# Attention scores from stacked high and low parts in one float32r product, with the eight batches written out

## What was changed

Each key and each query is split into a part rounded to float32r (high) and the rest (low). The 128 rows of one product now hold, for one head of 32 rows, high, low, high, low keys against high, high, low, low queries. Keys are split by POOL during the scan and stored to DRAM as two tensors; queries are split by ACT and DVE after their projection and go through DRAM too. For each batch, POOL copies four tiles of keys and one of queries from f32 to float32r. The products write 362 columns, one of them shared by both halves. The staging places become three for values and four for keys; key and value buffers move, the key tiles are four single ones; the weights of the next product are loaded later. The loop over the batches is written out.

```diff
-        KX = [at(2888 * e, KD, S) for e in range(2)]
-        QBX = [at(12664, KD, 4, L), at(9600, KD, 4, L)]
+        KZ = [at(2892 * m, 4 * S, dt=F32R) for m in range(KD)]
+        QZ = [at(11568 + 1600 * e, 4 * KD * L, dt=F32R) for e in range(2)]
+        KIN, QIN = [beside(25344 + 2888 * j, 4 * S) for j in range(2)], beside(31120, 4 * KD * L)
...
         def xbatches(eng, turn):
 
-            turn(0, None, 1, 0)
-            with eng.Fori(0, B // 2 - 1) as two:
-                turn(two * 2 + 1, two * 2, two * 2 + 2, 1)
-                turn(two * 2 + 2, two * 2 + 1, two * 2 + 3, 0)
-            turn(B - 1, B - 2, None, 1)
+            for b in range(B):
+                turn(b, b - 1 if b else None, b + 1 if b + 1 < B else None, b % 2)
             turn(None, B - 1, None, 0)
...
                 if i < 2 * KD:
-                    first = i // 2 * S + i % 2 * SH
-                    sp.dma_start(kx_dram[b, :, first:first + SH], kv_stage(g)[:, 0:SH]).then_inc(s_kv[g % 6], 16)
+                    first, n = i % 2 * SH, key(g)
+                    sp.dma_start(kx_dram[b * KD + i // 2, :, first:first + SH], KRAW[n % 4]).then_inc(s_kst[n % 4], 16)
+                    sp.wait_ge(k_split, 2 * n + 2)
+                    sp.dma_start(kl_dram[b * KD + i // 2, :, first:first + SH], KLO[n % 4]).then_inc(s_kst[n % 4], 16)
...
+            def load_keys(b, m):
+                n = KD * b + m
+                if n >= 2:
+                    sp.wait_ge(converted, 5 * ((n - 2) // KD) + KEY_TURN[(n - 2) % KD])
+                for s in range(4):
+                    src = (kx_dram, kl_dram)[s % 2][n, :, :]
+                    sp.dma_start(KIN[n % 2][s * DH:(s + 1) * DH, :].rearrange("d (j s) -> d j s", j=4),
+                                 src.rearrange("(j d) s -> d j s", d=DH)).then_inc(s_kin[n % 2], 16)
+
+            def load_queries(b):
+                if b:
+                    sp.wait_ge(converted, 5 * b - 2)
+                for s in range(4):
+                    src = (q_dram, ql_dram)[s // 2]
+                    sp.dma_start(QIN[s * DH:(s + 1) * DH, :].rearrange("d (h q) -> d h q", q=L),
+                                 src[:, :, :, b * L:(b + 1) * L].rearrange("d j m q -> d (j m) q")).then_inc(s_qin, 16)
...
             def scores(b, h, e):
 
                 pe.wait_ge(x_free, b * H1 + (h + 1))
+                m, j = h // 4, h % 4
+                if j == 0:
+                    pe.wait_ge(converted, b * 5 + max(3, KEY_TURN[m]))
                 for half in range(2):
-                    last = pe.matmul(PS[0:L, 2 * (h % 2) + half, 0:SH], QBX[e][:, h // 4, h % 4, :],
-                                     KX[e][:, h // 4, half * SH:(half + 1) * SH], start=True, stop=True)
+                    last = pe.matmul(PS[0:L, 2 * (h % 2) + half, 0:SH + 1], QZ[e][:, (j * KD + m) * L:(j * KD + m + 1) * L],
+                                     KZ[m][:, j * S + half * (SH - 1):j * S + half * (SH - 1) + SH + 1], start=True, stop=True)
                 last.then_inc(x_full, 1)
...
+            for n in range(B * 2 * KD):
+                g = n // (2 * KD) * NKV + n % (2 * KD)
+                pool.wait_ge(kv_ev, g + 1)
...
+                pool.tensor_copy(KHI[n % 2], KRAW[n % 4]).then_inc(k_split, 1)
...
+                pool.tensor_tensor(KLO[n % 4], KRAW[n % 4], KHI[n % 2], ALU.subtract).then_inc(k_split, 1)
...
             def xattn_pool(b, prev, nxt, e):
-                if b is not None:
-                    if not isinstance(b, int) or b:
-                        pool.wait_ge(x_free, b * H1 - (H1 - 2))
-                    for s in range(4):
-                        rows = slice(s * DH, (s + 1) * DH)
-                        pool.tensor_copy(QBX[e][rows, :, s, :], QX[rows, :, bass.ds(b * L, L)]).then_inc(qbx, 1)
+                for m in range(KD):
+                    pool.wait_ge(x_full, b * H1 + 4 * (m + 1))
+                    convert_keys(nxt, m)
+                    if m == 1:
+                        convert_queries(nxt, 1 - e)
```

More of the change, by code:

```diff
@@ L159, in program @@
         BCS = at(19648, T, rows=2 * N)
-        ALOG, AA, KEEP, INV, TINY = (at(20448 + 64 * j, KD, N) for j in range(5))
+        ALOG, AA, KEEP, INV, TINY = (at(36672 + 64 * j, KD, N) for j in range(5))
         sm = at(20800, 8, rows=N)
@@ L176, in program @@
         xkw, xvw = at(33600, KC, D), at(33600 + KC * D, KC, D)
-        STG = [SQ[:, :, :].rearrange("p k t -> p (k t)")[:, D * j:D * (j + 1)] for j in range(6)]
+        VSTG, KRAW = ([SQ[:, :, :].rearrange("p k t -> p (k t)")[:, first + n * j:first + n * (j + 1)] for j in range(places)]
+                      for first, n, places in ((0, D, 3), (3 * D, SH, 4)))
+        KHI = [at(19200 + 362 * j, SH, dt=F32R) for j in range(2)]
+        KLO = [beside(first, SH) for first in (36992, 37353, 37714, 40832)]
         LATE_STG = [at(6400 + D * j, D) for j in range(6)]
-        kx_dram = nc.dram_tensor("keys", [B, P, KD * S], F32).ap()
+        kx_dram, kl_dram = (nc.dram_tensor(name, [B * KD, P, S], F32).ap() for name in ("keys", "keys_low"))
+        q_dram, ql_dram = (nc.dram_tensor(name, [DH, 4, KD, T], F32).ap() for name in ("queries", "queries_low"))
         vx_dram = nc.dram_tensor("values", [B, P, SJ * D], F32).ap()
-        s_x, s_consts, s_wa, s_dw = sem("x_loaded"), sem("consts_loaded"), sem("gate_weights_loaded"), sem("delta_w_loaded")
+        s_x, s_consts, s_wa, s_dw = sem("x_loaded_then_keys_stored"), sem("consts_loaded"), sem("gate_weights_loaded"), sem("delta_w_loaded_then_queries_stored")
         s_rows_out, s_bc = sem("bc_rows_stored"), [sem(f"bc_loaded_{e}") for e in range(4)]
-        s_kv, kv_full, kv_ev = [sem(f"kv_stored_{j}") for j in range(6)], sem("kv_bank_full"), sem("kv_bank_read")
-        gate_pe, gate_act, setup = sem("gate_product"), sem("gate_act"), sem("setup_dve")
+        s_vst, s_kst = [sem(f"values_stored_{j}") for j in range(3)], [sem(f"keys_stored_then_loaded_{j}") for j in range(3)] + [s_x]
+        keys_before = [0, 0, 0, 16]
+        k_split, kv_full, kv_ev = sem("keys_split"), sem("kv_bank_full"), sem("kv_bank_read")
+        gate_pe, gate_act, setup = sem("gate_product"), sem("gate_act"), sem("setup_dve_then_queries_low")
         dve = Count(sem("dve_done"))
         proj, proj_ev = sem("projected"), sem("projection_read")
-        sp_dve, sp_act = sem("softplus_dve"), sem("softplus_act")
+        sp_dve, sp_act = sem("softplus_dve"), sem("softplus_act_then_queries_high")
         ad_ready, ad_free = sem("decay_ready"), sem("decay_read")
@@ L219, in kv_bank, with key, value, value_stage @@
             return (4 + g) % 8 if g < 8 else 4 + g % 4
[L221 to L227, removed]
+        def key(g):
+            return g // NKV * 2 * KD + g % NKV
+        def value(g):
+            return g // NKV * SJ + g % NKV - 2 * KD
+        def value_stage(g):
+            return VSTG[value(g) % 3] if g < ALL_KV - LATE else LATE_STG[g - (ALL_KV - LATE)]
+        def values_stored(n, j):
+            return 16 * len(range(j, n, 3))
+        def keys_stored(n, j):
+            return keys_before[j] + 32 * len(range(j, n, 4))
         def sp_step(m):
@@ L372, in batches3 @@
             turn(None, None, B - 1, 1)
-        xqw, VT = at(9600, KD, D), at(11648, KD, L)
-        KX = [at(2888 * e, KD, S) for e in range(2)]
-        QX = at(5776, KD, T)
-        QBX = [at(12664, KD, 4, L), at(9600, KD, 4, L)]
+        xqw, VT = at(18166, KD, D), at(20566, KD, L)
+        KZ = [at(2892 * m, 4 * S, dt=F32R) for m in range(KD)]
+        QZ = [at(11568 + 1600 * e, 4 * KD * L, dt=F32R) for e in range(2)]
+        KIN, QIN = [beside(25344 + 2888 * j, 4 * S) for j in range(2)], beside(31120, 4 * KD * L)
+        QX, QXL = (beside(first, KD * T).rearrange("p (k t) -> p k t", k=KD) for first in (32720, 35920))
+        QXH = [at(24038 + 400 * j, HALF, dt=F32R) for j in range(3)]
         AO2 = at(14966, KD, T)
@@ L381, in program @@
         PTX = [Rf[:, 0:4 * SJ * L].rearrange("p (j q) -> p j q", q=L), at(18166, 4 * SJ, L)]
-        RT16, RB, HEADS = at(12160, L, rows=H1), at(12260, KD, L), at(41266, KD, P, rows=H1)
-        VX = [at(24576 + 3072 * e, SJ, D) for e in range(2)]
-        w1x, w2x = at(30720, KD, 2 * D), at(34816, 2 * KD, D)
+        RT16, RB, HEADS = at(39888, L, rows=H1), at(39988, KD, L), at(41266, KD, P, rows=H1)
+        VX = [at(first, SJ, D) for first in (20966, 32720)]
+        w1x, w2x = at(25344, KD, 2 * D), at(35792, 2 * KD, D)
         SX = [at(41778 + 48 * e, 3, H1, rows=L) for e in range(2)]
@@ L388, in program, with score_halves @@
         ptx_act = sem("xprobs_read_act")
-        qx_read, qbx = sem("qx_read"), sem("qx_copied")
+        qx_read, converted = sem("qx_read"), sem("operands_converted")
+        qx_high, highs_before = sp_act, 3 * KD
+        qx_low, lows_before = setup, 5
+        s_qst, stored_before = s_dw, 16
+        KEY_TURN = (1, 2, 4, 5)
+        def score_halves(i):
```

(122 more changed lines are left out.)

10 lines of the change are left out of this document (4 added, 6 removed).

## The program it belongs to

```python
def _L1_xattn_ref(x, y, Wq, bq, Wk, bk, Wv, bv, W1, b1, W2, b2):
    NUM_HEADS = 16                       # HEAD_DIM = 512 // 16 = 32
    q = (x @ Wq + bq).reshape(B, N, NUM_HEADS, HEAD_DIM)     # N = 100
    k = (y @ Wk + bk).reshape(B, M, NUM_HEADS, HEAD_DIM)     # M = 722
    v = (y @ Wv + bv).reshape(B, M, NUM_HEADS, HEAD_DIM)
    scores = jnp.einsum('bnhd,bmhd->bhnm', q, k) * scale
    attn = jax.nn.softmax(scores, axis=-1)
    out = jnp.einsum('bhnm,bmhd->bnhd', attn, v).reshape(B, N, IMAGE_DIM)
    h = jax.nn.relu(out @ W1 + b1)
    return h @ W2 + b2
```

## Where the time went without the edit

| what | value |
|---|---|
| time, median of 3 runs | 2314.04 us (2312.53 to 2314.12) |
| the profiled execution, its own time | 2309.97 us |
| span of its profile | 2308.4 us |
| mean granted TensorE clock | 0.953 |
| PE busy | 2060.7 us, 89% |
| DVE busy | 1493.0 us, 65% |
| ACT busy | 864.5 us, 37% |
| POOL busy | 105.1 us, 5% |
| bytes moved by DMA | 301.39 MB |

### One profiled run, no edit

One profiled execution on the slowest core, in us unless ns is written; L12 is line 12 of the kernel. 1 busy time (PEld: TensorE's weight loads), 2 busy tenths in 40 slices (PEclk: granted clock), 3 DMA queues, 4 the chain that ended last, 5 costly groups with the idle time before them and its releaser, 6 DMA issues.

```text
span 2308.4 us, 27121 instructions
## 1 busy us (share of the span) xinstructions
PE 2060.7 (89%) x9777; PEld 1351.1 (59%) x9777; DVE 1493.0 (65%) x2013; ACT 864.5 (37%) x1362; POOL 105.1 (5%) x166
## 2 busy tenths in 40 slices
PE   5999999999998798999999988987888888969997
PEld 3555555556565697777777745845555555534443
DVE  2899998776767448999997335534555551056664
ACT  2533333211120237888886213313444442021221
POOL 0000000110101030000001100001000000000000
PEclk9999999999999799999999997589999999979998
DMA  5556653623223138999996200040211200300000
GB/s 188 190 169 174 189 171 102 241 89 122 85 93 128 40 108 313 362 360 361 361 360 255 91 0 1 0 175 1 103 52 51 96 7 1 150 0 5 10 5 11
DMA packets 89051, 301.39 MB, mean 131 GB/s; under 512 B 11352, under 2 KB 30540, under 8 KB 70412
## 3 DMA queue, kind: packets, MB, share of 16 engines
q1 hardware_dynamic: 80620, 276.48, 33.4%
q0 software_dynamic: 8352, 23.87, 3.2%
HBM read 252.50 MB, written 47.81 MB: 130 GB/s over the span
## 4 chain that ended last, share of the span: by engine, by line
PE 69%; DVE 13%; issue 10%; ACT 5%; POOL 1%; DMA 1%; SPq 0%; ACTq 0%; DVEq 0%
PE PS L963 7%; PE PS L1063 6%; PE PS L836 6%; PE PS L745 5%; PE PS L756 4%; PE PS L859 3%; PE PS L1080 3%; DVE ARENA L1584 3%; PE PS L840 3%; DVE ARENA L1568 2%; PE PS L975 2%; PE PS L1035 2%; PE PS L890 2%; PE PS L1042 2%; PE PS L935 2%
## 5 line engine op out<-in xcount | busy, mean ns | idle before, releaser
L1754 DVE TENSOR_TENSOR SPLIT<-REST,SPLIT 128x1024 fp32r<-128x1024 f32 x244 | 295.1, 1224 | 32.3 <-ACT SPLIT L1214 20.2
L1214 ACT ACTIVATE SPLIT<-REST 128x1024 fp32r<-128x1024 f32 x244 | 256.1, 1059 | 60.5 <-PE PS L863 37.4
L1947 DVE TENSOR_REDUCE ARENA<-PS 100x1 f32<-100x722 f32 x128 | 116.4, 909 | 166.0 <-PE PS L963 165.5
L963 PE MATMUL PS<-ARENA 128*100 128x361 f32 x512 | 191.1, 498 | 5.0 <-issue 4.7
L1342 ACT ACTIVATE SQ<-PS,ARENA 100x722 f32<-100x722 f32 x128 | 110.4, 863 | 211.7 <-DVE ARENA L1947 211.7
L836 PE MATMUL PS<-SPLIT 128*128 128x512 f32 x640 | 172.9, 392 | 1.5 <-issue 1.5
L1063 PE MATMUL PS<-ARENA 128*128 128x512 f32 (+1 forms) x336 | 137.0, 569 | 0.7 <-ACT ARENA L1400 0.7
L836 PEld LDWEIGHTS PS<-SPLIT 128*128 128x128 f32 x640 | 121.2, 190 | 27.0 <-issue 1.8
L745 PE MATMUL PS<-ARENA 128*100 128x361 f32 x384 | 124.3, 475 | 4.9 <-ACT ARENA L1175 4.9
L679 PE MATMUL PS<-ARENA 128*128 128x512 f32 (+1 forms) x288 | 128.5, 592 | 0.0
L674 PE MATMUL PS<-ARENA 128*128 128x361 f32 x384 | 123.2, 466 | 0.0
(11 more groups left out here) (290 smaller groups left out, 3536.6 us busy)
## 6 DMA issues: line engine op xcount, KB each, us to landing
REST<-in_wcr SPq DMA_DIRECT2D x120, 1024.0 KB, 5.5
ARENA<-bc_rows SPq DMA_DIRECT2D x32, 800.0 KB, 5.7
ARENA<-in_ctxT SPq DMA_DIRECT2D x16, 1083.0 KB, 9.9
keys<-SQ SPq DMA_DIRECT2D x64, 180.5 KB, 6.0
ARENA<-keys SPq DMA_DIRECT2D x8, 1444.0 KB
ARENA<-values SPq DMA_DIRECT2D x8, 1280.0 KB
values<-SQ SPq DMA_DIRECT2D x35, 256.0 KB, 6.2
ARENA<-in_wf POOLq DMA_DIRECT2D x33, 256.0 KB, 3.3
```

The costliest lines, as they stand in the source:

```text
L963: last = pe.matmul(PS[0:L, 2 * (h % 2) + half, 0:SH], QBX[e][:, h // 4, h % 4, :], KX[e][:, h // 4, half * SH:(half + 1) * SH], start=True ...
L1214: act.activation(CHW[c % 4].rearrange("p j o -> p (j o)"), CR[slot][:, c % 2 * CW:(c % 2 + 1) * CW], ACT.Copy).then_inc(ck_high, 1)
L1754: v.tensor_tensor(CLW[c % 4].rearrange("p j o -> p (j o)"), CR[slot][:, c % 2 * CW:(c % 2 + 1) * CW], CHW[c % 4].rearrange("p j o -> p (j ...
```

## A guess before measuring

With PE relieved, the attention was taken to be bound by the chain of a pair of heads, DVE's 22.7 us a batch the floor. 2314 - 104 (attention) + 10 (preparation) = 2220 us, range 2175 to 2275.

## Measured

The edit cost 2.8% of the run time.

The changed kernel takes 2377.42 us (median of 4, 2372.76 to 2384.35) against 2313.28 us before: ratio 1.0283, 95% interval 1.0254 to 1.0311. It is slower by 64 us. The profiled execution has a span of 2377.1 us, 68.7 us more than before.

A forecast was written before the change was run, and what follows sets the result against it.

The forecast's parts named there:

- the preparation: Before the attention: queries' way through DRAM about 4 us, scan stage's new work about 6 us, together 10 us added.
- the price of the scan stage's new work: Scan stage, DVE busy 137 of 140 us: key splits on POOL, fewer staging places and stores cost about 6 us.
- the time of a batch: Sixteen-head attention: a batch falls from 44.0 to about 31 us, so eight batches save 104 us.
- The 6 us: Scan stage: forecast cost of key splits on POOL, fewer staging places and stores behind them in the sync queue.
- The attention: score products: Score products on PE: 0.19 us each, 6.1 us a batch instead of 23.9, so PE falls to about 18.6 us.
- The attention: transfers: Attention loads: from 3.0 to about 8.2 MB a batch, some 21 us in packets as large, plus 3 us for waits.
- The attention: the chain of a pair: Attention, scores through copies for two heads: sets the pace at 28 us a batch, with DVE's 22.7 us as floor.
- The rival with the clock: Attention: emptier PE loses its clock, 18.6 us become 37, batch returns to 44 us, total 2324 us; slower overall 0.05.

## Afterwards

### Why the prediction was wrong

The forecast was 2220 us; measured were 2377 us. It took the attention to fall by 104 us (eight batches at 31 us, not 44) and the preparation to cost 10 us. The preparation costs 61.4 us in the scan and 2.4 us before the first score, with 3.8 us in the stages between them that no run took apart; and the attention gains nothing (360.1 us, 359.0 before). So two steps failed: the price of the scan stage's new work, and the time of a batch. The scan's 61 us are nearly all of the measured loss of 64 us; of the miss of 157 us, about 105 us are the gain in the attention that did not come, and 55 us the scan.

**The main cause of the loss: the key split on POOL in the scan stage, with the stores around it.** The prediction saw that DVE is busy 137 of 140 us there, and priced splits, staging places and stores together at 6 us. The scan became 61.4 us longer. With the split cut from 361 columns to 2, and all waits, stores and places kept, the kernel took 2330.8 us, 46.6 us less, and DVE's four large operations of a round (it makes 64 rounds) fell back from 1953, 1248, 1146 and 1174 ns to 1826, 1046, 984 and 969. With the low keys' store taken out as well, and one more staging place for the values, the scan ended at 382.5 us, against 382.1 us before the change. So about 47 us are POOL's operations beside DVE's, and about 14 us are ACT, which makes the scan's exponentials, waiting for a staging place to be stored. The 6 us were not worked out from any row: the 64 copies and 64 subtractions were taken almost as work on an engine with nothing to do, but they lengthen the one engine that is full.

The Trainium skill bears on it (SBUF is the on-chip memory that holds the operands, GpSimd is POOL): "SBUF — State Buffer", section "Who interferes with whom", says that a DVE instruction with two SBUF inputs contends with a GpSimd instruction that reads SBUF. The traces agree, on both sides: DVE's operations on two tensors lengthen by 7 to 22%, and a POOL subtraction of only two columns takes 1143 ns on average beside them, 191 ns at least. The same section says that DVE instructions with at most one SBUF input, outside the two-port modes, do not contend. The attention agrees: there DVE's reduction from PSUM takes 903 ns beside POOL's conversions, against 909 ns before, and POOL copies 2888 columns in 2595 ns.

**The attention: score products.** That PE would be relieved was right, and the size was not: 6.1 us a batch was forecast, and 92.8 us over eight batches, 11.6 us each, were measured, down from 23.9. The size, 0.19 us a product, was scaled from a stage of long runs of products at full clock. Here the granted clock was 0.70 to 0.78 in the middle batches; and the products come two by two, and even at a clock of 1.00 such a pair holds PE for 0.56 to 0.58 us, 0.28 each. With PE kept busy by useless products, at 0.93 over the attention, they still took 77.0 us.

**The attention: transfers.** The prediction put 8.2 MB a batch at 21 us "in packets as large", and 3 us for waits. The bytes were right (33.05 MB in four batches). The time was 40.4 us of all 16 DMA engines a batch, nearly the whole of its 42.7 us, and DMA set the pace. The prediction took the rate of loads that fill 128 partitions with long rows, and the new loads write 32 partitions each. With the same packets written over 128 partitions, the kernel took 2354.0 us, DMA's share fell from 0.95 to 0.70, and a batch from 42.7 to 40.7 us (the rows are then also read in another order, which is not separated). That each load had its own quarter of the partitions, so that four of them fill all 128, did not make up for it. The Trainium skill, "SBUF — State Buffer", section "Door 1: The DMA port swizzle", says that a transfer's bandwidth depends on how many of 16 ports its partitions reach, and that 32 partitions reach half of them. The trace agrees: 235 ns a packet of 2888 bytes (median) against 115.

**The attention: the chain of a pair.** A pair of heads passes from scores to maximum, exponential, transposes and copies on three engines. 28 us a batch was taken for it, from DVE's 22.7 us of work and some hand-overs. Without any key load after the first batch it was 37.1 us, and with PE kept at a clock of 0.96 besides, 35.9 us. The pipeline drains at each product with the values, every second pair: even in a batch at a clock of 1.00, of 35.2 us, DVE waits 12.0 us at the four of them. This could be read before the change. Lines of the kernel before around one such product, in order of time:

```profile
1702.73 0.49 ACT L1333 ACTIVATE ARENA<-PS 128x400 f32<-128x400 f32 x1
...
1703.28 1.25 PE L985 MATMUL PS<-ARENA 128*32 128x100 f32 x48 [1.69 <-ACT ARENA L1333]
...
1704.55 1.38 PE L963 MATMUL PS<-ARENA 128*100 128x361 f32 x4
...
1705.97 0.91 DVE L1947 TENSOR_REDUCE ARENA<-PS 100x1 f32<-100x722 f32 x1 [3.64 <-PE PS L963]
```

DVE waits 3.64 us for the scores that follow the product with the values, and PE has waited 1.69 us for ACT's copy. Cheaper scores do not shorten the copy that PE waits for. A busy share of 52% on DVE (22.7 of 44.0 us) was read as a floor that could be reached, and it was a loop with hand-overs between three engines.

**The rival with the clock**, that an emptier PE loses its clock, its work takes 37 us and the batch goes back to 44 us, was half right. PE did lose its clock, from 0.96 to between 0.70 and 0.78, which is a mix of the two levels, 1.2 and 2.4 GHz, and the batch came out at 42.7 us; but PE's work took only some 30 us of it. What the clock costs can be read in part. With the key loads spread over 128 partitions, PE waited for no load in two batches, and yet they took 41.0 us each at 0.71, with PE busy for 31.1; without the loads a batch took 37.1 us at 0.85, with PE busy for 26.6 and as many products; with useless products to fill PE's waits it took 35.9 us at 0.96. DVE and ACT worked as long in all three. Read so, behind the loads' own delay, some 2 us, stands the clock with about 5 us, and behind it the order of the work; but no run changed the clock alone, as the loads and the useless products changed with it.

What stays open: how the 14 us of the stores divide between the missing places, the added store and SyncE's wait before it; why the clock stays lower while key loads run that nobody waits for; and what the start of the attention costs. POOL waits 37.3 us for the first key tile of the second batch, issued behind the second half of the queries, the values and a weight; no run took this apart.

### What to carry to other kernels

Price work that moves to an idle engine by what runs beside it: look which operands the full engine reads in that stage, and expect POOL's operations to lengthen DVE operations that read two tensors from SBUF, and to be held up by them. Price a load by the partitions that one transfer writes as well as by bytes and packets, and compare it with a row of the same shape. Before taking a stage down to the busy time of its next engine, find its longest wait in the timeline and ask whether the change shortens what ends it. And before emptying PE, ask what its lower clock will add to the products that are left on the chain.

### What the runs showed of the hardware that was not expected

- A POOL copy of two columns takes 733 ns on average in the scan stage (0.18 us at least, 1.72 at most), and a subtraction of two columns 1143 ns, while DVE works on two tensors; the same engine copies 400 columns in 518 ns in the causal attention.
- Packets of 2888 bytes take 235 ns (median) in loads of 32 partitions and 115 ns in loads of 128, though four of the former, one behind the other, fill all 128 partitions.
- Useless products made the kernel faster: with 38 more a batch (two records each, 408 records against 332) the attention went from 320.3 to 307.0 us, while the granted clock of its 50 us stretches rose from between 0.81 and 0.86 to between 0.91 and 1.00.
